# Down weights of the feed-forward part loaded in the last unit, into the buffer of the even units' values

## What was changed

The down weights get a place of their own, the first 1536 columns of V[0], which now outlives the main loop. SyncE loads them slab by slab (k = 10 to 15, six transfers) at the end of its loop stream, once unit 62 has read its values from V[0] and all 16 slabs are in wtd. The down matmuls wait for these six. Behind the barrier the transfer of slabs 10 to 15 is gone, the one for gate and up covers slabs 0 to 10 instead of 0 to 9, and it stands behind the same load of x as before.

```diff
--- before.py
+++ after.py
@@ -284,6 +284,13 @@
             c0, c1 = max(k * WC, h * HC), min(k * WC + WC, h * HC + HC)
             if c0 < c1:
                 q.dma_start(e.gu[h][:, c0 - h * HC:c1 - h * HC], dr.wtd[k, :, c0 - k * WC:c1 - k * WC]).then_inc(s["egw"], 16)
+
+    def edn():
+        sp.wait_ge(s["R"], CH * (NU - 1))
+        sp.wait_ge(s["dwd"], 16 * KH)
+        for k in range(GUC // WC, KH):
+            c0 = max(k * WC, GUC)
+            q.dma_start(e.dn[:, c0 - GUC:k * WC + WC - GUC], dr.wtd[k, :, c0 - k * WC:]).then_inc(s["wsd"], 16)
 
     def index(w):
         if not inside(w) or w % 4:
@@ -430,6 +437,7 @@
         sto(NU - 1)
         nl(NU - 1)
         decoded(NU - 1)
+        edn()
         sp.wait_ge(s["dwd"], 16 * KH)
         sp.wait_ge(s["doa"], 32)
 
@@ -2638,7 +2646,6 @@
     def gate_up(b, t):
         i = (b - EB) * FT + t
         pe.wait_ge(s["ws"], 16)
-        pe.wait_ge(s["wsd"], 16)
         pe.wait_ge(s["xt0"], NT // 2 + 2 * (b - EB) + 2)
         pe.wait_ge(s["h"], FT * EB + i - 1)
         if t == FT - 1:
@@ -2654,7 +2661,7 @@
             ins.then_inc(s["gu"], 1)
 
     def down(b, n):
-        pe.wait_ge(s["wsd"], 16)
+        pe.wait_ge(s["wsd"], 16 * (KH - GUC // WC))
         pe.wait_ge(s["h"], b * FT + FT)
         pe.wait_ge(s["fo"], 2 * (b - 1) + n // 2 + 1)
         for t in range(FT):
@@ -2734,13 +2741,12 @@
                           dr.x.rearrange("(n p) h -> p n h", p=128)[:, 8 * j:8 * j + 8, :]).then_inc(s[f"x{j}"], 16)
 
     def ws(sem, k0, k1):
-        nc.sync.dma_start(f.ws[:].rearrange("p (k c) -> p k c", k=KH)[:, k0:k1],
+        nc.sync.dma_start(f.ws[:].rearrange("p (k c) -> p k c", k=GUK)[:, k0:k1],
                           dr.wtd[k0:k1].rearrange("k p c -> p k c")).then_inc(s[sem], 16)
 
     nc.sync.dma_start(f.A[:, CH:2 * CH, :], dr.accd[1]).then_inc(s["da1"], 16)
-    ws("wsd", GUK - 1, KH)
     xs(1)
-    ws("ws", 0, GUK - 1)
+    ws("ws", 0, GUK)
     xs(2)
     xs(3)
     for b in range(9):
@@ -2799,7 +2805,9 @@
         g.A = alloc(ctx, "A", [128, NT, HID])
         g.CV = alloc(ctx, "CV", [128, 4, S])
         g.GB = alloc(ctx, "GB1", [128, 2, CH, 128])
+        g.V = alloc(ctx, "V0", [128, CH, 2, 128])
         e = Bag()
+        e.dn = g.V[:].rearrange("p c r d -> p (c r d)")[:, 0:FT * HID]
         cv, gb = g.CV[:].rearrange("p t n -> p (t n)"), g.GB[:].rearrange("p r c n -> p (r c n)")
         e.hb = [[cv[:, 512 * t:512 * t + 512] for t in range(FT)],
                 [gb[:, 512 * t:512 * t + 512] for t in range(4)] + [cv[:, 512 * t:512 * t + 512] for t in (6, 7)]]
@@ -2816,7 +2824,7 @@
             m.CV = g.CV
             m.QK = alloc(lp, "QK", [128, 6, S])
             m.K = [alloc(lp, f"K{i}", [128, CH, 128]) for i in range(3)]
-            m.V = [alloc(lp, f"V{i}", [128, CH, 2, 128]) for i in range(2)]
+            m.V = [g.V, alloc(lp, "V1", [128, CH, 2, 128])]
             m.GB = [alloc(lp, "GB0", [128, 2, CH, 128]), g.GB]
             m.AB = [alloc(lp, f"AB{i}", [128, CH, 2]) for i in range(2)]
             m.X = [alloc(lp, f"X{i}", [128, 2 * CH, 128]) for i in range(2)]
@@ -2901,11 +2909,11 @@
             f.rstd = alloc(tmp, "rstd2", [128, 3, NT])
             f.tn = alloc(tmp, "tn2", [128, NT])
             f.tp = alloc(tmp, "tp2", [128, 3, NT])
-            f.ws = alloc(tmp, "ws", [128, WCOLS])
+            f.ws = alloc(tmp, "ws", [128, GUK * WC])
             f.hb = [alloc(tmp, f"hb{i}", [128, FT, 512]) for i in range(2)]
             f.sg = [alloc(tmp, f"sg{i}", [128, 512]) for i in range(2)]
             f.gu = f.ws[:, 0:GUC].rearrange("p (h n) -> p h n", h=2)
-            f.dn = f.ws[:, GUC:].rearrange("p (t n) -> p t n", t=FT)
+            f.dn = e.dn.rearrange("p (t n) -> p t n", t=FT)
             ffn_sp(nc, s, f, dr)
             ffn_dve(nc, s, g, f, bk)
             ffn_pe(nc, s, g, e, f, bk)
```

## What the kernel has to compute

```python
x = x + _layernorm(attn(_layernorm(x), W_qkv, W_z, W_b, W_a, W_out, conv_w, dt_bias, A_log, norm_w))
x = x + _layernorm(ffn(_layernorm(x), lut, gate_idx, up_idx, down_idx))

def ffn(x, lut, gate_idx, up_idx, down_idx):   # INTER = 688, HIDDEN = 256, 16 table entries
    gate = einsum('bsh,oh->bso', x, lut[gate_idx])
    up = einsum('bsh,oh->bso', x, lut[up_idx])
    h = silu(gate) * up
    return einsum('bsh,oh->bso', h, lut[down_idx])
```

## Where the time went without the edit

| quantity | value |
|---|---|
| time, median of 3 runs | 4329.88 us (4328.74 to 4330.48) |
| profiled execution: time, span | 4325.86 us, 4324.1 us |
| PE busy | 4169.7 us (96%) |
| DVE busy | 3618.1 us (84%) |
| POOL busy | 3028.6 us (70%) |
| ACT busy | 2590.9 us (60%) |
| DMA queue q1 | 337.86 MB, 31.9% of 16 engines |

### Its profile

The page is one execution under the profiler, slowest core; times in us unless marked ns, Lnnn a source line. Parts: engine busy times, 40 slices in busy tenths (PEclk is TensorE's granted clock), DMA queues, the critical chain, the costliest instruction groups (busy, mean ns, idle before and its releaser), DMA issues. The chain is left out here.

```text
span 4324.1 us, 91678 instructions
## 1 busy us (share of the span) xinstructions
PE 4169.7 (96%) x29748; PEld 3124.3 (72%) x29748; DVE 3618.1 (84%) x7996; ACT 2590.9 (60%) x5686; POOL 3028.6 (70%) x8986
## 2 busy tenths in 40 slices
PE   4899999999999999999999999999999999998998
PEld 2577777777777777777777777777777777776665
DVE  6788888888888888888888888888888888888454
ACT  3566666666666666666666666666666666665311
POOL 1777777777777777777777777777777777776231
PEclk8899999999999999999999999999999999999999
DMA  5333323333333333333333233333343333322110
GB/s 154 74 77 81 90 65 83 81 90 74 77 89 90 80 73 77 89 89 74 80 95 87 65 84 81 90 69 93 78 102 74 77 80 86 90 64 72 35 49 25
DMA packets 879055, 343.73 MB, mean 79 GB/s; under 512 B 742384, under 2 KB 828144, under 8 KB 869360
## 3 DMA queue, kind: packets, MB, share of 16 engines
q1 hardware_dynamic: 878576, 337.86, 31.9%
HBM read 256.87 MB, written 80.86 MB: 78 GB/s over the span
## 5 line engine op out<-in xcount | busy, mean ns | idle before, releaser
L1061 DVE SCALAR_TENSOR_TENSOR CV<-pp,CW,CV 128x1023 f32<-128x1023 f32 (+2 forms) x768 | 979.2, 1275 | 18.9 <-ACT CV L1717 12.1
L450 PE MATMUL pp<-A,W 128*128 128x512 f32 x2048 | 973.9, 599 | 15.0 <-DVE CV L1061 9.5
L2193 POOL TENSOR_TENSOR UL<-UL,TM 128x126 f32<-128x126 f32 (+22 forms) x1984 | 735.0, 370 | 155.4
L2190 POOL TENSOR_TENSOR TM<-UL,XL 128x126 f32<-128x126 f32 (+22 forms) x1984 | 701.7, 354 | 152.3 <-issue 12.5
L1817 ACT ACTIVATE VS<-qa,EB 128x128 f32<-128x128 f32 x1024 | 319.4, 365 | 471.6 <-PE qa L577 471.5
L1204 DVE SCALAR_TENSOR_TENSOR St<-St,TAB,kv 128x128 f32<-128x128 f32 x1024 | 309.8, 344 | 347.6 <-PE kv L587 342.6
L450 PEld LDWEIGHTS pp<-A,W 128*128 128x128 f32 x2048 | 368.6, 193 | 284.4 <-issue 266.6
L631 PE MATMUL emit<-Wo,NTr 128*128 128x256 f32 x2048 | 496.5, 385 | 1.6 <-ACT NTr L1850 1.6
L610 PE MATMUL emit<-Wz,A 128*128 128x256 f32 x2048 | 494.6, 384 | 0.0
L631 PEld LDWEIGHTS emit<-Wo,NTr 128*128 128x128 f32 x2048 | 373.7, 190 | 91.0 <-issue 29.7
L1806 ACT ACTIVATE QE<-qa,TAB 128x128 f32<-128x128 f32 x1024 | 316.7, 361 | 195.7 <-PE qa L567 194.2
(11 more groups left out here) (309 smaller groups left out, 8807.3 us busy)
## 6 DMA issues: line engine op xcount, KB each, us to landing
GB<-gcd SPq DMA_DIRECT2D x64, 1024.0 KB, 5.6
W<-wqkv SPq DMA_DIRECT2D x256, 128.0 KB, 3.8
kb<-TB SPq DMA_DIRECT2D x256, 128.0 KB
XL<-xb SPq DMA_DIRECT2D x128, 256.0 KB, 4.0
K<-kb SPq DMA_DIRECT2D x64, 512.0 KB, 4.8
UL<-c_u SPq DMA_DIRECT2D x64, 256.0 KB, 2.9
xb<-X SPq DMA_DIRECT2D x512, 32.0 KB, 1.6
Wz<-wz SPq DMA_DIRECT2D x64, 256.0 KB, 4.6
```

Of the source, the lines that this page charges most:

```text
L450: ins = t.matmul(bk.pp[:, 512 * h:512 * h + 512], m.W[:, c, k, :], m.xnT[:, w // KH % 2, c, 512 * h:512 * h + 512], start=c == 0, stop=c == 1)
L1061: v.scalar_tensor_tensor(m.CV[:, t, d:S], bk.pp[:, 0:S - d], m.CW[:, w % KH, t, 3 - d:4 - d], m.CV[:, t, d:S], ALU.mult, ALU.add).then_inc ...
L2190: gp.tensor_tensor(m.TM[:, 0:a, 0:b], m.UL[:, 0:a, k:k + 1].to_broadcast([128, a, b]), m.XL[:, k, k + 1:32].unsqueeze(1).to_broadcast([128 ...
L2193: gp.tensor_tensor(m.UL[:, 0:a, k + 1:32], m.UL[:, 0:a, k + 1:32], m.TM[:, 0:a, 0:b], ALU.subtract).then_inc(s["sub"], 1)
```

## On the chip

Run time stayed within half a per cent, down by 0.19%.

| | before | after |
|---|---|---|
| time, median of 11 runs | 4328.74 us (4322.81 to 4330.48) | 4318.19 us (4313.62 to 4322.64) |
| profiled execution: time, span | 4325.86 us, 4324.1 us | 4320.62 us, 4318.8 us |

Ratio after to before 0.9981, 95% interval 0.9974 to 0.9989: 8.2 us faster, between 4.8 and 11.3. The difference of the two medians is 10.55 us and lies in that interval; the text goes by the ratio.

A forecast was written before the change was run, and what follows sets the result against it. From the first gate matmul TensorE is the chain almost without a gap, so a shift at the seam should reach the end whole: 7.1 + 2.6 - 0.5 = 9.2 us, giving 4320.8 us, range 4317.5 to 4324.5.

The forecast's parts named there:

- The wait, forecast 7.1 us: Behind the barrier, TensorE starts the down matmuls at about 4099.2 instead of 4106.35: 7.1 us removed.
- Its premise: Before the barrier: last decoded slab written at 4079.9, write about 2 us, so six small loads have some 15 us to land.
- The step that they cost the main loop nothing: End of the main loop: the six early loads cost it nothing, since SyncE had only waits left.
- The clock, forecast 2.6 us: First down group behind the barrier: with the clock kept it gives back 7.77 - 5.18 = 2.6 us.
- too short for the clock to fall: At the barrier, TensorE's remaining idle time does not lower its clock, still 0.97 over 4098 to 4101 before the change.
- VectorE, forecast 0.5 us: After the downs, block 2's transposes wait for VectorE's normalised rows, fourth ending about 4120.9: about 0.5 us new TensorE wait.
- The second and the third term: In the sum 7.1 + 2.6 - 0.5: 2.6 us from the first group's clock, and 0.5 us of new wait for VectorE's rows.

## Afterwards

### Why the prediction was right

The forecast was 4320.8 us, 9.2 us faster than a median of 4329.88 us (the difference is 4320.7), from three terms: 7.1 us of waiting removed, 2.6 us given back by the clock, 0.5 us of new waiting for VectorE. Measured: a ratio of 0.9981 (0.9974 to 0.9989), 8.2 us faster, and 4318.19 us. From SyncE's first issue behind the barrier to the first gate matmul the trace shows 32.36 us before and 23.02 us after, 9.34 us less.

**Main cause.** TensorE no longer waits behind the barrier for the down weights, and no longer loses its clock there: 7.11 us of waiting and 2.33 us of slow matmuls are gone. With the early loads put back behind the barrier and everything else left as changed, that stretch took 33.27 us and the kernel the time of the one before (ratio 1.0001, 0.9991 to 1.001).

**The wait, forecast 7.1 us.** The down matmuls of the first two blocks run in four groups of 12 (24 records each in the trace). The first group started 7.30 us after the first issue before and 0.19 us after it in the changed kernel: 7.11 us. This step held. Its premise held too, that there is time enough to load: the last decoded slab was written at 4084.0, the six loads were issued from 4086.2 to 4088.5, and the barrier opened at 4103.1. The step that they cost the main loop nothing held too: from the issue of that write to the barrier 19.15 us passed in the kernel before and 19.14 us in the changed one, and TensorE is busy 7.00 of 7 us in the stretch that contains them, in both kernels, while the traffic is 112 instead of 20 GB/s. The Trainium skill, "DMA: Bandwidth & Descriptors", section "Rules for kernel authors", advises to issue a transfer early, compute, and wait for its semaphore late, so that its fixed cost overlaps; the trace agrees, with the load's 6.87 us gone from the chain.

**The clock, forecast 2.6 us.** The mechanism was right, the size a little too large. The four down groups took 23.31 us before and 20.98 us after, 2.33 us less: the first took 7.77 us before and 5.42 us after. The forecast set the first group, which starts behind a pause, against 5.18 us, the time of a group that follows another without one. Behind a pause a group takes some 0.25 us more at the full clock too (5.42 us here, 5.45 us in the run with matmuls to fill the wait told below), and this part of the 2.6 us was never the clock's. The idle time at the barrier was indeed too short for the clock to fall. In the kernel before, the granted clock went from 1.00 to 0.50 (2.4 to 1.2 GHz) while TensorE idled, and was still 0.50 two microseconds after the matmuls had begun. In the changed kernel it stayed at 1.00. With 8 matmuls to fill the wait and no load moved, the first group still started 7.33 us after the first issue but took 5.45 us instead of 7.77, and the stretch was 2.29 us shorter (ratio 0.9989, 0.998 to 0.9999). The Trainium skill, "TensorE: Matmul & The Clock Gate", section "Part 1: The HAM clock gate (the "warmup" mystery)", states that the low level is the default and that activity releases the full one; both traces agree.

**VectorE, forecast 0.5 us.** The right place, too large a size. The end of the downs to the first gate matmul grew from 1.75 to 1.85 us, by 0.10 us, because the first transposes of block 2 run while the last of its normalised rows are still being written. The forecast also took these rows to end 0.3 us too late: it added four durations of 0.41 us, and the rows start 0.33 us apart. That VectorE's chain now binds was shown by loading A, the attention output from which VectorE works, second in the changed kernel: the stretch grew by 3.02 us, all that A kept VectorE waiting longer. In the kernel before, a load of A that came 2.2 us later had cost nothing.

**The sum.** 7.11 + 2.33 - 0.10 = 9.34 us against 9.2 us. The second and the third term were both taken too large, by 0.3 and 0.4 us with opposite signs, and so nearly cancelled.

**What was not the cause.** Loading the down weights ahead of A, behind the barrier, brought only 2.25 us in the trace (ratio 0.9995, 0.9985 to 1.0004): the transfer took 4.56 us, TensorE idled, and the first group ran at the low clock with 8.22 us. The buffer of the even units' values is only what makes room for an early load; the order of the queue is not the point.

**What is less sure.** The time moved by 8.2 us (4.8 to 11.3) and the trace gives 9.4; these agree within the interval and cannot be told apart. That the absolute time came out within 2.6 us of the forecast is in part luck: the median of the kernel before itself lay between 4323.97 and 4328.74 us in three sessions. The barrier opened 4.1 us later in the one profiled execution of the changed kernel than in that of the kernel before, with a stretch at clock 0.66 near 4000 us that the kernel before did not show. The early loads are not the reason. They are issued 80 us behind that stretch, and from the issue of the last slab's write, which they follow, to the barrier the same 19.1 to 19.2 us pass in the two kernels with early loads and in the five without. The stretch also appeared, at 0.66, in a kernel with the main loop of the one before, and was missing (1.00) in one that has the early loads. What moves the barrier by up to 9 us from one trace to another further ahead in the main loop stays open.

### What to carry to other kernels

Where a barrier separates two parts, look at what the first engine behind it waits for, and whether a buffer that is already dead in the last iteration can hold it; the price to count is the wait and the low clock that follows it, here 7.1 and 2.3 us. Reordering the loads behind the barrier keeps the fixed part of the first one and the clock loss, and gave 2.25 us of 9.3. Before counting on more, time the next chain: here VectorE's rows ended within half a microsecond of TensorE's down matmuls. A further microsecond would need both chains to be shorter, VectorE's (which starts with the load of A) and the down matmuls; an earlier A alone could give back about the 0.10 us that TensorE lost to it, an estimate from the two traces that no run tested. And to fill a wait with matmuls, take the time of one from the program's count and not from the trace's: 16 fp32 matmuls stood in it as 32 records.

### What the runs showed of the hardware

- With A loaded second, TensorE stood still for 2.8 us, ran eight transposes in 1.3 us, and stood still for 0.8 us more. The granted clock was 1.00 up to 4123 us and fell only then, to 0.50, behind the first pause and not in it: the first four matmul records behind it took 3.46 us instead of 1.96. In the changed kernel a pause of 1.2 us at the barrier left the clock at 1.00.
- Each fp32 matmul of the program stood in the trace as two matmul records with a weight load each (16 as 32): 0.87 us for one of 512 columns at the full clock. A down group of 12 matmuls of 256 columns took 5.18 us behind another and 5.42 or 5.45 us behind a pause.
- The price of one fall of the clock was not constant: the first down group took 7.77, 8.22 and 8.43 us in three kernels where TensorE had idled for 5.6 to 8.6 us, against 5.42 or 5.45 us behind a pause at the full clock.
- Six loads of 93 to 135 KB take SyncE about 0.5 us each to issue one after another (4100.4 to 4102.9), so in a place where an engine waits for the last of them they are no better than one load of 810 KB: the last landed 7.5 us after the first issue behind the barrier, against 7.3 us.
